# Empty gather slots take their own rows, and a layer's own logits are looked up before its run's rows arrive

## What was changed

Two things are changed. First, an empty slot, which gathered row `MID` (1562) whatever its lane, now gathers row 24 times its lane. To tell an empty slot from a slot whose source is `MID`, sources at or above `MID` are placed one higher and put back when read. Second, the first layer takes the second layer's numbers of steps: `match` stands in slot 14 of the run before in place of 19, and the five parts of `find` in slots 15 to 19, ahead of `turn_x`, in place of slots 21 to 25, behind it. The slots of `turn_x` (20), the maxima (21), `turn_ends` (22), the chain (23), the carry (24), the join (25), `turn_most` (26), the logits (27) and the scale (29) stay as they are. For the first run, `find` comes ahead of `turn_x` too.

```diff
+        above, vacant = (spare[:, x * 512:x * 512 + TILES] for x in range(2))
+        own_row = sb("own_row", [P, 1])
...
+                own.did(dve.tensor_scalar(own_row[:], iota_col[:], float(N // P), -float(MID), ALU.mult, ALU.add))
...
-                own.did(dve.tensor_scalar(src16[:], src_raw, -float(MID), None, ALU.add))
-                own.settle()
+                own.did(dve.tensor_scalar(far[:], src_raw, float(MID), None, ALU.is_ge))
+                link(dve.tensor_scalar(src16[:], src_raw, -float(MID), None, ALU.add))
+                link(dve.tensor_tensor(src16[:], src16[:], far[:], ALU.add))
...
-                own.did(dve.tensor_scalar(k["src_col"][:], ps_src[:, 0:TILES], float(MID), None, ALU.add))
+                own.did(dve.tensor_scalar(above[:], ps_src[:, 0:TILES], 0.0, None, ALU.is_gt))
+                own.did(dve.tensor_scalar(vacant[:], ps_src[:, 0:TILES], 0.0, own_row[:, 0:1], ALU.is_equal, ALU.mult))
+                own.settle()
+                link(dve.scalar_tensor_tensor(above[:], ps_src[:, 0:TILES], float(MID), above[:], ALU.add, ALU.subtract))
+                link(dve.tensor_tensor(k["src_col"][:], above[:], vacant[:], ALU.add))
...
         if wide:
...
-            at_x, at_find, at_ends, at_carry, at_most, at_scale = 1, 2, 3, 5, 7, 10
-            at_max, at_chain, at_join, at_logits, at_old = 2, 4, 6, 8, 9
             mixer = None
...
-            at_x, at_find, at_ends, at_carry, at_most, at_scale = 6, 1, 8, 10, 12, 15
-            at_max, at_chain, at_join, at_logits, at_old = 7, 9, 11, 13, 14
             mixer = Mixer(nc, a, k, sb, s, pt, side, mixed)
...
+        at_x, at_find, at_ends, at_carry, at_most, at_scale = 6, 1, 8, 10, 12, 15
+        at_max, at_chain, at_join, at_logits, at_old = 7, 9, 11, 13, 14
         STEP = K - 1 - at_scale
```

## The computation

```python
edge_index = jnp.stack([src, dst])
xn = _layernorm(x, axis=-1)
# gnn: loops on the first 625 nodes are appended to src/dst, then twice (4 heads, then 1 head):
#   h = (x @ W).reshape(n, heads, ch);  es = (h * a_src).sum(-1);  ed = (h * a_dst).sum(-1)
#   e = leaky_relu(es[src] + ed[dst], 0.2);  m = segment_max(e, dst);  w = exp(e - m[dst])
#   out = segment_sum(h[src] * w / segment_sum(w, dst)[dst], dst) + b
x = x + gnn(xn, edge_index, ...) + mix(xn[None], ...)[0]
x = x + ffn(_layernorm(x, axis=-1)[None], ...)[0]      # top 2 of 8 experts
```

## The kernel as it stood

| | |
|---|---|
| time of the profiled execution | 2171.07 us |
| span | 2169.3 us |
| sort of the edges, up to the first gather | 0 to 406.7 us |
| first layer's gathers | 406.7 to 947.0 us |
| first layer's end (last sum added) | 999.4 us |
| second layer's gathers end | about 1748 us |
| GpSimd busy | 1022.5 us, 840 gathers of 986 ns |

### Profiler output for the unedited kernel

The page is one execution under the profiler, slowest core; times in us unless marked ns, Lnnn a source line. Parts: engine busy times, 40 slices in busy tenths (PEclk is TensorE's granted clock), DMA queues, the critical chain, the costliest instruction groups (busy, mean ns, idle before and its releaser), DMA issues. The chain is left out here.

```text
span 2169.3 us, 30058 instructions
## 1 busy us (share of the span) xinstructions
PE 1602.1 (74%) x8230; PEld 1065.5 (49%) x8230; DVE 1361.4 (63%) x4055; ACT 670.3 (31%) x2201; POOL 1022.5 (47%) x1024
## 2 busy tenths in 40 slices
PE   6577886147778677765448798888978885599996
PEld 6455662124445444443324464655646554466654
DVE  8797779447777778668456646467464668632322
ACT  2223430044746547455300111112111122233332
POOL 3001210377777777730377755456455510055553
PEclk9799997566776767667757787878978877599998
DMA  4212210244444444440545433434334433733332
GB/s 120 74 56 79 97 63 1 88 122 123 123 140 122 131 134 123 139 52 20 190 139 162 142 96 114 116 89 133 96 113 116 95 36 107 256 62 57 54 57 30
DMA packets 112588, 220.38 MB, mean 102 GB/s; under 512 B 30943, under 2 KB 73102, under 8 KB 112302
## 3 DMA queue, kind: packets, MB, share of 16 engines
q0 software_dynamic: 53952, 133.20, 25.6%
q1 hardware_dynamic: 45224, 72.14, 9.6%
q10 hardware_dynamic: 13254, 13.12, 2.0%
HBM read 190.85 MB, written 28.47 MB: 101 GB/s over the span
## 5 line engine op out<-in xcount | busy, mean ns | idle before, releaser
L949 POOL DMA_INDIRECT rows_h<-table,src_col x840 | 828.2, 986 | 606.2 <-PE ps_o L1253 216.9
L1253 PE MATMUL ps_o<-rows_h,to_dst 128*128 128x260 f32 (+1 forms) x1680 | 639.3, 504 | 130.3 <-DVE acc L1098 65.5
L1098 DVE TENSOR_TENSOR acc<-acc,ps_o 128x260 f32 (+1 forms) x840 | 355.2, 423 | 254.7 <-PE ps_o L1253 200.2
L1253 PEld LDWEIGHTS ps_o<-rows_h,to_dst 128*128 128x128 f32 x1680 | 357.1, 241 | 290.2 <-issue 143.5
L1158 ACT ACTIVATE rows_h<-rows_h 128x64 f32<-128x64 f32 x1260 | 301.9, 332 | 0.0
L1080 DVE TENSOR_SCALAR to_dst<-iota_row,dst_col,weight 128x128 f32<-128x128 f32 x420 | 141.7, 353 | 18.9 <-issue 11.8
L1914 POOL DMA_INDIRECT out<-add,into_i x56 | 88.4, 1578 | 106.5 <-DVE add L2071 92.6
L1074 DVE TENSOR_SCALAR to_dst<-iota_row,dst_col 128x128 f32<-128x128 f32 x420 | 121.3, 302 | 15.4 <-issue 11.0
L1513 ACT ACTIVATE mix_gT<-ps_up,mix_b_col 128x512 f32<-128x512 f32 (+1 forms) x56 | 36.0, 643 | 238.8 <-PE ps_up L1605 238.8
L2193 PE MATMUL ps_xt<-ffn_w,add 128*128 x224 | 108.1, 605 | 0.7 <-ACT add L2121 0.7
L1605 PE MATMUL ps_up<-mix_hnT,mix_w 128*128 128x512 f32 (+1 forms) x224 | 107.4, 607 | 0.0
(11 more groups left out here) (507 smaller groups left out, 2713.3 us busy)
## 6 DMA issues: line engine op xcount, KB each, us to landing
dst_b<-dst_row SPq DMA_DIRECT2D x28, 960.0 KB, 5.3
rows_h<-table,src_col POOLq DMA_INDIRECT x840, 2.9
lo_b<-lo_row SPq DMA_DIRECT2D x20, 640.0 KB, 4.0
ffn_w<-in_L_ffn_W SPq DMA_DIRECT2D x2, 4096.0 KB, 21.2
mix_xg<-xn_rows ACTq DMA_DIRECT2D x12, 514.0 KB, 4.3
table<-tabrow POOLq DMA_DIRECT2D x25, 130.0 KB, 2.6
table<-tabrow SPq DMA_DIRECT2D x25, 129.0 KB, 2.4
xn_rows<-by_run POOLq DMA_DIRECT2D x5, 642.5 KB, 5.0
```

The source lines that it names most:

```text
L949: pool.indirect_dma_start(rows[:, t % ROWS, :], None, table, bass.IndirectOffsetOnAxis(k["src_col"][:, t:t + 1], 0)).then_inc(gathered[t / ...
L1098: dve.tensor_tensor(at, at, ps_o[t % OUTS][:, 0:W], ALU.add).then_inc(S["added"], 1)
L1253: pe.matmul(ps_o[t % OUTS][:, 0:W], to_dst[:, t % RING, :], rows[:, t % ROWS, :], start=True, stop=True).then_inc(S["summed"], 1)
```

## Forecast, written ahead of the run

GpSimd's gathers were taken to bound the first layer, so gains come only where they end: -4.8 us (last rows) - 3 (`find`) + 2.7 (sort) = about -5 us, so 2170 us, range 2162 to 2176.

## Measured

The edit cost 1.2% of the run time.

The changed kernel takes 2199.68 us (median, 2198.65 to 2202.15) against 2173.6 us for the kernel before on the same chip: a ratio of 1.0121, 95% interval 1.0103 to 1.0139, so about 26 us slower. The forecast was 2170 us, in a range of 2162 to 2176.

A forecast was written before the change was run, and what follows sets the result against it.

The forecast's parts named there:

- The lookup of the own logits moves into slack, in 13 of 14 runs: First layer: `find` ahead of `turn_x` gains nothing in 13 of 14 runs, as earlier weights free no slot GpSimd awaits.
- The size of the lookup: The 30 small matmuls of `find` on TensorE, between the last source logits and the weights: 3.2 us busy, 1.0 us issue.
- The gathers set the pace, not the chain from the turn to the weights: First layer: GpSimd's gathers bound each run, 0.95 + 0.30 = 1.25 us a tile, 37.5 us a run of 30.
- The chain gets 3 us shorter, once: After the last gather: of 14.2 us from source logits to weights, moving `find` takes off 3 us, once.
- The last rows are late because they are one row: First layer's last gathers: empty tiles read one row 128 times; rows of their own take off about 4.8 us.
- The sort costs 2.7 us: VectorE in the sort: three more operations at the source columns, two at the keys, adding about 2.7 us.
- The way in which it could end slower: Last rows late for their descriptors' number, freed 3 us lost to VectorE's chain: 2178 us; slower by over 0.2%, chance 0.07.

## Afterwards

### Why the prediction was wrong

The forecast was 5 us faster (2170 us); the kernel took 2199.68 us, 26 us slower than 2173.6. Point by point:

- **The lookup of the own logits moves into slack, in 13 of 14 runs.** This step failed, and with it the sign. The main cause of the loss: the lookup (`find`: five parts of six small matmuls, with a sum of the running work between each two) now stands ahead of the turn of the source logits (`turn_x`) on TensorE, whose queue is worked in order, and takes longer than TensorE had to spare. With the order changed alone the kernel took 2202.99 us (1.0139); with the whole change but the lookup put back behind the turn it took 2164.45 us (0.9953). In the changed kernel the turn comes 6.4 to 8.0 us after its input (`x_flat`) is begun, from the fifth of the 14 runs on; before, 0.36 us after. The prediction took the room from GpSimd's pace and set no wait of TensorE against the time for which the lookup holds it. The trace of the kernel before had the size of that wait: 51.5 us in 12 waits between 480 and 920 us, 4.3 us each.

```profile
PE ps_x L1197 <- ACT x_flat L1148: 51.5, 12, 8.6
```

- **The size of the lookup.** It was counted as 3.2 us busy and 1.0 us of issue. From the first to the last of its parts 8.5 us pass in both kernels, sums between them included. Ahead of each part TensorE's queue reads six block numbers into registers: 0.82 us and 1.47 us in turn, 5.4 or 6.1 us for the five, none of it counted as busy. With the block numbers left out of the lookup, its 30 matmuls kept, the parts begin over 4.1 us and the kernel takes 2161.39 us. With them read once, ahead of all parts, the parts begin over 5.0 to 5.5 us and it takes 2170.96 us (0.9992), 28.7 us less than the whole change: all of the loss is given back. The Trainium skill, Perfetto Trace Analysis, section Sequencer Loop, says that a sequencer reads one instruction after another and executes control instructions itself. The trace agrees: the read ahead of the first part begins 0.04 us after the one-hot matrix of the keys (`match`) is done, and the first matmul starts 1.0 us after it, with no reads 0.06 us after it. The Trainium skill, DMA: Bandwidth & Descriptors, section Latency and other measured facts, gives a `tensor_load` a floor of about 600 ns; the reads of this trace, `TENSOR_LOAD` in its rows, are above it.
- **The stop ahead of the lookup.** The prediction has no term for it. In its new place the lookup has to wait for `match` on VectorE, and TensorE stands still up to 3 us ahead of the first part. With `match` alone five slots earlier the kernel took 2183.45 us (1.0051), 16 us less than the whole change, and the first layer ended 13 of the 31 us earlier, so about half of the loss hangs on this stop. The two shares do not add up: one reading ahead of the wait also fills the stop, and gives back everything by itself.
- **The gathers set the pace, not the chain from the turn to the weights.** True of the kernel before, by little. The prediction put a run of gathers at 37.5 us; they took 38.5 us, as a gather took 0.98 us in the mean and not 0.95. It drew from this that nothing upstream mattered. But the round from the weights (22 to 23 us of messages on ScalarE), over the turn, to the next weights is a second bound close below the first: 22.14 + 0.34 + 13.80 = 36.28 us in the shortest run of the kernel before, 2.2 us less. With 6.4 to 8 us between `x_flat` and its turn and 11.5 to 12.5 us from there to the weights it is 41 to 42 us, over the gathers' 38.5, and the mean from run to run became 41.67 where it had been 39.06. Ten such periods account for 26 us of the 31 by which the first layer ends later, 2.4 us are the sort's. The rest of the program was 3 us shorter in this profile; among the profiles of this study it varied by 8.5 us, with the same code there, so nothing is read from that.
- **The chain gets 3 us shorter, once.** Right in kind: from the turn to the weights 13.9 us became 11.5 to 12.5 us, so 2 us. The later turn outweighed it.
- **The last rows are late because they are one row.** Right: with the rows changed alone the kernel took 2168.68 us (0.9973, 0.9958 to 0.9988), 6 us less. From the last gather to the reading of its logits 3.3 us pass in place of 8.7, 5.4 us less, for a forecast of 4.8. That profile's first layer ends only 2.4 us earlier, which is what the forecast makes of the rows and the sort; what the rest of the 6 us comes from is open. In the whole change none of it shows, since the last gather is over 20 us before it is needed.
- **The sort costs 2.7 us.** Right: 2.4 us at the first reading of logits, 3.0 us with the rows changed alone. With the order changed alone, and the sort as before, that reading came 0.65 us earlier, so about half a microsecond of this is scatter.
- **The way in which it could end slower** was sought in the gathers' descriptors and in VectorE; TensorE's queue was not among them.

### What to carry to other kernels

Before work is moved ahead of a wait on an engine that works in order, compare the length of that wait, run by run, with the whole time that the work holds the engine: from its first to its last instruction, with register reads, the waits for its own inputs and the stops between, not the busy time. Read the values that address such work in one go, in time in which the engine waits anyway, and look at the duration of the read itself: here it was 2.4 or 7.1 us for the same 30 numbers. Look also for the second bound: when one engine sets the pace by 2 us in 39, a few microseconds put into another loop hand the pace to that loop. Where a ragged layout leaves empty slots to be gathered, give each lane a row of its own.

### What the hardware showed that was not expected

- Gathers in which all 128 lanes read one row of about 1 KB held the 16 DMA engines at 70 to 99% while they moved 50 to 104 GB/s; with a row for each lane such tiles took 10 to 49% at 67 to 150 GB/s.
- Reading six numbers from SBUF into registers of TensorE's queue took 0.82 us when the first stood at entry 0, 12, 24 and 1.47 us when it stood at 6, 18, 30; thirty numbers took 2.4 us and 7.1 us. VectorE's reads of the same row of numbers alternate too, with 0.81 and 1.41 us.
- Six small matmuls addressed by registers span 0.80 us where TensorE has nothing running ahead of them, and 0.35 to 0.47 us where their registers were filled long before and a sum was still running; with fixed addresses they span 0.30 to 0.35 us.
- The wide bf16 operation of `match` on VectorE stretches a gather issued beside it: with `match` at 600.60 to 601.94 us the gather at 601.27 us took 1.49 us, others 0.95 us. The Trainium skill, SBUF — State Buffer, section SBUF: two separate sides, tells of a port pair that VectorE and GpSimd share and that one of them holds for a whole instruction. The trace agrees, as this gather ended 0.82 us after `match` did, and others that were issued within 0.1 us of its start ended 0.12 us after it. It is 0.4 to 1.0 us a run, before and after.
